# Two self-attentions on one core: ring slots of one bank with one head's maxima each, projections through the ring, one group per period

## The chip, the cores and the metric

One core of a Trainium2 chip runs the whole program: four small transformer layers, each with an attention and a feed-forward part, over 8 batches of 256 tokens with 128 channels. The core has five engines with queues of their own: TensorE (PE in the profile; its weight loads stand apart as PEld), VectorE (DVE), ScalarE (ACT), GpSimd (POOL) and SyncE (SP), which issues the transfers. They wait for one another by semaphores that are written out by hand. The metric is the device time of one execution in microseconds. The kernel before took 3694.36 us as the median of three runs (3685.41 to 3697.60).

## The reference

Only the two self-attentions are touched. Layer 0 (causal, head size 8) and the first attention of layer 1 (head size 32, where the softmax runs over all keys and the weights of future keys are set to zero afterwards) both have 16 heads over 256 tokens:

```python
# layer 0                                    # layer 1, first attention
att = q @ k.T * 8 ** -0.5                    a = softmax(q @ k.T * 32 ** -0.5)
att = where(tril(ones(T, T)), att, -inf)     mask = arange(t)[None, :] > arange(s)[:, None]
y = softmax(att) @ v                         a = a * mask
x = x + (y @ Wp.T + bp)                      x_out = x + (a @ v) @ li1_w + li1_b
```

Everything else (the cross-attentions, the feed-forward parts, the norms) is left as it is.

## The kernel before, in words

One function, `self_heads` (line 670), serves both attentions; `causal` is true for layer 0 and false for layer 1. Work comes in 32 groups (`SG`): one batch times four heads. Each head has 32 rows (partitions) of the array to itself, at 32 j to 32 j + 31 for head j of its group; in layer 0 the 8 channels of a head are padded to 32. All matmuls on data are fp32, which the trace shows as two weight loads and two matmul records each.

A group goes through these steps:

- **project** (lines 746 to 752): q, k and v of the group from the normalized tokens, into three of the four score banks; ScalarE copies them to `qkv` (line 850, or 853 to 855 with a bias).
- **max** (lines 753 to 768): the scores of three heads at once, into the three banks of the ring, one head per bank; in layer 0 a matmul of the whole array per head and token tile adds the mask (line 766). VectorE takes the row maxima (lines 875 and 877, or 880) straight from the three banks. GpSimd splits the negated maxima of a group into two bf16 pieces (`cut`, lines 931 and 933).
- **neg** (lines 769 to 775): a transpose turns the maxima into rows; VectorE copies them out (line 887).
- **scores** (lines 776 to 795): the transposed scores of all four heads into the four score banks, minus the maxima (line 788), plus the mask in layer 0 (line 793); ScalarE takes the exponentials (line 861).
- **sums** and **weigh** (lines 796 to 827): the denominators and the weighted values; VectorE divides (**take**, lines 895 and 897). In layer 1, GpSimd first multiplies the exponentials by the mask (line 954).
- **out** (lines 828 to 835): every fourth group, the output projection of one batch; VectorE adds it to the residual (line 901).

PSUM has eight banks: four for scores and projections (`sbanks`), three for the ring (`rbanks`), and one that weigh and sums share. The ring is one resource: a max step fills all three banks, a neg or an out step uses the first bank, and each waits until the step before it in the ring has been read (`ring_free`). The score banks are one resource in the same way (`s_free`): projections and scores wait for one another.

The order of all steps on all engines is one list, `heads_plan` (line 637). It holds a hand-written period of three groups, in which four max steps of three heads cover twelve heads. Each engine walks through that list and does its part of each step, so the list sets every engine's order.

Of the kernel before, what the change touches and what calls it, by code (L numbers as in the profile page):

```python
# [22 lines left out]
P = 128  # L23
# [613 lines left out]
def heads_plan():  # L637

    period = [("scores", 0, 0), ("weigh", -1, 2), ("sums", -1, 2), ("neg", 0, 1), ("project", 1, 0), ("take", -1, 2),
              ("max", 0, 3), ("scores", 0, 1), ("max", 1, 0), ("weigh", 0, 0), ("project", 1, 1), ("neg", 0, 2),
              ("sums", 0, 0), ("take", 0, 0), ("max", 1, 1), ("scores", 0, 2), ("weigh", 0, 1), ("sums", 0, 1),
              ("take", 0, 1), ("out", 0, 0), ("out", -1, 1), ("out", -1, 2), ("project", 1, 2), ("neg", 1, 0),
              ("max", 1, 2)]
    plan = []
    for r in range(-2, SG // 3 + 3):  # L650
        for kind, ahead, i in period:
            n = (4 if kind == "max" else 3) * (r + ahead) + i
            if kind == "max":
                if 0 <= 3 * n < 4 * SG:
                    plan.append((kind, n))
            elif 0 <= n < SG:
                if kind != "out":
                    plan.append((kind, n))
                elif n % 4 == 3:
                    plan.append((kind, n // 4))  # L660
    slot, ring = {}, {}
    for step in plan:
        if step[0] in ("project", "scores"):
            slot[step] = len(slot)
        elif step[0] in ("max", "neg", "out"):
            ring[step] = len(ring)
    return plan, slot, ring


def self_heads(nc, k, causal, scale, xq, xk, wq, wk, wv, qb, kb, vb, w1, b1, x, xo, later=(), loads=()):  # L670
# [6 lines left out]
    plan, slot, ring = heads_plan()  # L677
    with ExitStack() as ctx:
        def sb(name, shape, dt=F32):
# [15 lines left out]
        s_full, s_free, ring_full, ring_free, pv_done, summed, divided, o_free, kept, cut, half = sems(  # L695
            nc, ctx, "s_full", "s_free", "ring_full", "ring_free", "pv_done", "summed", "divided", "o_free", "kept",
            "cut", "half")
# [3 lines left out]
        sbanks, rbanks = k.ps[:, 0:4, :], k.ps[:, 4:7, :]  # L701
# [7 lines left out]
        def wait_filled(eng, step):  # L709
            eng.wait_ge(s_full, slot[step] + 1)  # L710

        def wait_drained(eng, step):
            eng.wait_ge(s_free, slot[step] + 1)

        def wait_ring(eng, step):
            eng.wait_ge(ring_full, ring[step] + 1)

        def wait_consumed(eng, step):
            eng.wait_ge(ring_free, ring[step] + 1)
# [3 lines left out]

        def heads(s):
            return [(i // 4, i % 4) for i in range(3 * s, min(3 * s + 3, 4 * SG))]
# [8 lines left out]
        def _(pe):  # L734
# [7 lines left out]
            for kind, n in plan:  # L742
                step = (kind, n)
                b, a = n // 4, n % 4
                if kind == "project":
                    wait(pe, s_free, slot[step])
                    pe.matmul(sbanks[:, 0, 0:S], wq[:, P * a:P * a + P], xq[:, S * b:S * b + S], start=True, stop=True)
                    pe.matmul(sbanks[:, 1, 0:S], wk[:, P * a:P * a + P], xk[:, S * b:S * b + S], start=True, stop=True)
                    for t in range(2):
                        ins = pe.matmul(sbanks[:, 2, P * t:P * t + P], xk[:, S * b + P * t:S * b + P * t + P],  # L750
                                        wv[:, P * a:P * a + P], start=True, stop=True)
                    ins.then_inc(s_full, 1)
                elif kind == "max":
                    wait_drained(pe, ("project", heads(n)[-1][0]))
                    wait(pe, ring_free, ring[step])
                    for t in range(QT):
                        nk = P * (t + 1) if causal else S
                        for u, (g, j) in enumerate(heads(n)):
                            ins = pe.matmul(rbanks[:, u, S * t:S * t + nk], q[rows(j), g % 4, P * t:P * t + P],
                                            key[rows(j), g % 4, 0:nk], start=(t == 0),  # L760
                                            stop=(t == QT - 1 and not causal))
                    if causal:
                        for t in range(QT):
                            for u in range(len(heads(n))):
                                at = S * t + P * t
                                ins = pe.matmul(rbanks[:, u, at:at + P], k.identb[:], hide[:], start=False,
                                                stop=(t == QT - 1))
                    ins.then_inc(ring_full, 1)
                elif kind == "neg":
                    pe.wait_ge(cut, 2 * n + 2)  # L770
                    wait(pe, ring_free, ring[step])
                    for t in range(QT):
                        ins = pe.transpose(rbanks[:, 0, :].bitcast(BF16)[:, P * t:P * t + P], pc[:, n % 2, t, :],
                                           k.identb[:])
                    ins.then_inc(ring_full, 1)
                elif kind == "scores":
                    wait(pe, s_free, slot[step])
                    wait_consumed(pe, ("neg", n))
# [5 lines left out]
                    for t in range(2):  # L784
                        at = 0 if t == 0 else S - W2
                        for j in range(4):
                            r = slice(SD * j, SD * j + 2)
                            ins = pe.matmul(sbanks[:, j, S * t:S * t + S - at], ones_b[r, :], neg_rows[r, n % 2, at:S],
                                            start=False, stop=(t == 1 and not causal))
                    if causal:  # L790
# [4 lines left out]
                    ins.then_inc(s_full, 1)  # L795
                elif kind == "sums":
                    wait_drained(pe, ("scores", n))
# [9 lines left out]
                elif kind == "weigh":  # L807
                    wait_drained(pe, ("scores", n))
                    wait(pe, o_free, n)
                    if n == 0 and vb is not None:  # L810
                        pe.wait_ge(row_in, 2)
                    v = qkv[:, n % 4, 2, :]
# [15 lines left out]
                elif kind == "out":  # L828
                    pe.wait_ge(o_free, 4 * n + 4)
                    wait(pe, ring_free, ring[step])  # L830
                    for t in range(QT):
                        o = rbanks[:, 0, P * t:P * t + P]
                        for a in range(4):
                            ins = pe.matmul(o, ot[:, n % 2, a, P * t:P * t + P], w1[:, a, :], start=(a == 0), stop=(a == 3))
                    ins.then_inc(ring_full, 1)

        @block.scalar
        def _(act):
# [5 lines left out]
            for kind, n in plan:  # L844
                step = (kind, n)
                if kind == "project":
                    wait(act, pv_done, n - 3)
                    wait_filled(act, step)
                    if qb is None:
                        act.activation(qkv[:, n % 4, :, :], sbanks[:, 0:3, 0:S], ACT.Copy).then_inc(s_free, 1)  # L850
                    else:
                        a = n % 4
                        act.activation(q[:, n % 4, :], sbanks[:, 0, 0:S], ACT.Identity, bias=qb[:, a:a + 1])
                        act.activation(key[:, n % 4, :], sbanks[:, 1, 0:S], ACT.Identity, bias=kb[:, a:a + 1])
                        act.activation(qkv[:, n % 4, 2, :], sbanks[:, 2, 0:S], ACT.Copy).then_inc(s_free, 1)
                elif kind == "scores":
                    wait(act, pv_done, n - 2)
                    wait(act, summed, n - 2)
                    wait_filled(act, step)
# [6 lines left out]
        def _(dve):  # L866
            for kind, n in plan:
                step = (kind, n)
                if kind == "max":
                    count, at = len(heads(n)), 3 * (n % 8)  # L870
                    if n >= 8:
                        dve.wait_ge(cut, 2 * heads(n - 8)[-1][0] + 2)
# [2457 lines left out]
```

## Time and profile before

| what | us |
|---|---|
| median of three runs | 3694.36 |
| the profiled execution, and its span | 3683.47, 3681.7 |
| layer 0's self-attention, first projection to last add | 265.58 |
| layer 1's self-attention, the same | 248.82 |

A row of a table by stretches gives, for each engine, the busy time and the number of instructions in brackets, then the granted TensorE clock as a share of full speed. A row of the timeline gives start and length in us, engine, line, operation, what it writes and reads, and how many instructions were merged into it; in square brackets the idle time of that engine before it, and who ended it. Lines of PEld are most useful for the pace of TensorE: the first weight load of a step marks where the step begins. Two rows may overlap, since matmuls are pipelined.

### The profile page before, as it was taken

The numbers are of one execution on the slowest core, as the hardware profiler recorded it, in microseconds if no ns is written. First come the engines' busy times: TensorE is split into PE (matmuls) and PEld (weight loads), VectorE is DVE, ScalarE is ACT, GpSimd is POOL, SyncE is SP. The second block draws the span as 40 slices with busy tenths as digits, with TensorE's granted clock in tenths as the row PEclk, the third lists the DMA queues.
The fourth block names the chain that finished last, engine by engine and source line by source line (L and its number), as shares of the span: only waits on it lengthen the run. The fifth ranks groups of instructions, "written<-read, shape, count | busy, mean of one in ns | idle before, by whom it ended". The sixth has DMA issues, their size and how long they took to land. (4 is left out here: it accounts for less than half of the span.)

```text
span 3681.7 us, 81479 instructions
## 1 busy us (share of the span) xinstructions
PE 3195.9 (87%) x32814; PEld 1692.8 (46%) x32814; DVE 2342.6 (64%) x4405; ACT 1847.4 (50%) x2371; POOL 1360.9 (37%) x910
## 2 busy tenths in 40 slices
PE   6898999999689837999999999986886699999985
PEld 4663333333266534555555555544553233333334
DVE  4556888888656553666555656623434576888877
ACT  2332777777433322555555555542223266777762
POOL 2001111110344351888888888872013311111003
PEclk8997999999899965999999999987887587999987
DMA  4200211110010021000000000001212132211100
GB/s 66 33 2 11 58 36 33 36 36 22 15 32 2 1 54 36 11 2 11 11 9 3 11 11 2 2 1 21 53 45 34 28 65 37 46 38 33 29 2 12
DMA packets 70470, 90.95 MB, mean 25 GB/s; under 512 B 37170, under 2 KB 51026, under 8 KB 70098
## 3 DMA queue, kind: packets, MB, share of 16 engines
q1 hardware_dynamic: 69666, 85.36, 11.4%
q8 instruction: 262, 4.29, 0.5%
q14 instruction: 110, 0.90, 0.1%
q10 hardware_dynamic: 432, 0.39, 0.0%
HBM read 35.09 MB, written 4.33 MB: 11 GB/s over the span
## 5 line engine op out<-in xcount | busy, mean ns | idle before, releaser
L2110 DVE TENSOR_REDUCE mx<-ps 128x2 f32<-128x802 f32 (+1 forms) x1372 | 1020.6, 778 | 240.7 <-PE ps L1989 220.4
L2054 ACT ACTIVATE probs<-ps 128x1024 f32<-128x1024 f32 (+1 forms) x832 | 825.8, 1024 | 196.9 <-PE ps L1974 190.5
L2495 DVE TENSOR_REDUCE mx<-ps 128x1 f32<-128x401 f32 x1024 | 534.4, 570 | 375.7 <-PE ps L2382 371.9
L2540 POOL TENSOR_TENSOR sums<-sums,probs 128x2048 f32<-128x2048 f32 x160 | 724.4, 4528 | 32.0 <-ACT probs L2466 21.0
L2382 PE MATMUL ps<-kt,qt 32*128 32x401 f32 x2048 | 542.8, 554 | 2.2 <-DVE mx L2495 2.0
L2007 PE MATMUL ps<-probs,v_cur 128*9 128x256 f32 x6656 | 543.6, 398 | 0.4 <-ACT probs L2054 0.4
L1989 PE MATMUL ps<-kt,qs 48*128 48x401 bf16 x2048 | 481.1, 361 | 51.6 <-DVE mx L2110 35.9
L2466 ACT ACTIVATE probs<-ps 128x1024 f32<-128x1024 f32 x384 | 383.0, 1023 | 226.5 <-PE ps L2360 223.5
L2360 PE MATMUL ps<-qt,kt 32*128 32x256 f32 (+1 forms) x3328 | 443.1, 383 | 0.0
L2151 POOL CAST max_pieces<-negm 128x8 bf16<-128x8 f32 x64 | 12.1, 189 | 1070.8 <-DVE negm L2115 1070.8
L1974 PE MATMUL ps<-qs,kt 50*128 50x256 bf16 (+1 forms) x3328 | 382.4, 285 | 11.2 <-DMA qs<-max_rows 9.3
L1989 PEld LDWEIGHTS ps<-kt,qs 48*128 48x128 bf16 x2048 | 128.3, 94 | 502.3 <-DVE mx L2110 280.5
L2360 PEld LDWEIGHTS ps<-qt,kt 32*128 32x128 f32 (+1 forms) x3328 | 301.3, 181 | 34.1 <-issue 14.0
L2382 PEld LDWEIGHTS ps<-kt,qt 32*128 32x128 f32 x2048 | 220.5, 189 | 80.4 <-DVE mx L2495 57.6
L2401 PE MATMUL ps<-probs,v_cur 128*32 128x256 f32 (+1 forms) x3328 | 226.0, 385 | 0.9 <-ACT probs L2470 0.9
L1974 PEld LDWEIGHTS ps<-qs,kt 50*128 50x128 bf16 (+1 forms) x3328 | 165.3, 100 | 129.8 <-issue 49.4
L861 ACT ACTIVATE probs<-ps 128x768 f32<-128x768 f32 (+1 forms) x128 | 110.4, 914 | 165.3 <-PE ps L793 91.6
L2351 PE MATMUL ps<-max_rows,ones_b 2*128 2x512 bf16 (+1 forms) x896 | 191.3, 369 | 0.2
L2007 PEld LDWEIGHTS ps<-probs,v_cur 128*9 128x9 f32 x6656 | 103.0, 89 | 180.9 <-issue 126.3
L931 POOL CAST max_pieces<-mx 128x8 bf16<-128x8 f32 x64 | 14.0, 218 | 348.8 <-DVE mx L877 231.5
L2401 PEld LDWEIGHTS ps<-probs,v_cur 128*32 128x32 f32 (+1 forms) x3328 | 85.2, 109 | 117.5 <-issue 81.0
L895 DVE RECIPROCAL rden<-ps 128x256 f32<-128x256 f32 x64 | 112.3, 1755 | 40.8 <-PE ps L804 40.8
(395 smaller groups left out, 4303.4 us busy)
## 6 DMA issues: line engine op xcount, KB each, us to landing
kt<-k SPq DMA_DIRECT2D x680, 50.0 KB
ctx_s<-in_ctx_t SPq DMA_DIRECT2D x16, 400.2 KB, 4.6
ctx_s<-ctx_norm_t SPq DMA_DIRECT2D x16, 400.2 KB
kt<-k SPq DMA_DIRECT2D x24, 200.1 KB
ctx_norm_t<-ctx_norm_t SPq DMA_DIRECT2D x8, 400.2 KB, 3.7
ctx_a<-in_ctx_t SPq DMA_DIRECT2D x8, 400.2 KB
ctx_b<-in_ctx_t SPq DMA_DIRECT2D x8, 400.2 KB
qs<-q SPq DMA_DIRECT2D x12, 256.0 KB
```

The lines of the kernel that those rows point to most:

```text
L1974: ins = pe.matmul(pair[0:m, j, S * (jj // 2):S * (jj // 2) + S], kt[b % 2][rows, g, P * t:P * t + m], qs[rows, g, S * b:S * b + S], start= ...
L1989: ins = pe.matmul(bank(step, i)[:, 0:CH], qs[rows, g, tok:tok + P], kt[b % 2][rows, g, lo:lo + CH], start=True, stop=True)
L2007: ins = pe.matmul(obank[32 * jj:32 * jj + 9, :], v[0:m, b % 2, t, 9 * h:9 * h + 9], pr[0:m, u % 3, at:at + S], start=(t == 0), stop=(t == ...
L2054: act.activation(pr[0:m, u % 3, :], pair[0:m].rearrange("p a n -> p (a n)"), ACT.Exp, scale=scale).then_inc(s_free, 1)
L2110: dve.tensor_reduce(mx[:, n % 2, i0:i0 + count], src, AX_X, ALU.max).then_inc(freed(step), 1)
L2351: pe.matmul(sbanks[0:m, j, 0:S * (last + 1)], ones_b[32 * j:32 * j + 2, 0:m], neg_rows[32 * j:32 * j + 2, n % 2, :].rearrange("p (a n) -> ...
L2360: ins = pe.matmul(sbanks[0:m, j, S * i:S * i + S], kt[rows(j), n % 4, P * t:P * t + m], qt[rows(j), b % 2, a, :], start=False, stop=last)
L2382: pe.matmul(rbank(step)[:, 0:CH], qt[rows(j), b % 2, a, q:q + P], kt[rows(j), n % 4, lo:lo + CH], start=True, stop=True).then_inc(ring_ful ...
L2401: ins = pe.matmul(obank[rows(j), :], v[0:m, n % 2, t, rows(j)], pr[0:m, (NW * n + w) % NPR, j, i, :], start=(t == 0), stop=(t == KT - 1))
L2466: ins = act.activation(pr[:, u % NPR, hs, :, :].rearrange("p j i n -> p (j i n)"), sbanks[:, hs, :].rearrange("p j n -> p (j n)"), ACT.Exp ...
L2495: dve.tensor_reduce(mx[:, n % 2, at:at + 1], rbank(step)[:, 0:CH], AX_X, ALU.max).then_inc(ring_free, 1)
L2540: pool.tensor_tensor(o, o, p, ALU.add).then_inc(added, 1)
```

## The change

- The ring's three banks become three slots of one bank each, with a `full` and a `free` semaphore per bank. A step in the ring takes the next bank in turn (`ring[step] % 3`), and waits only until the step three places before it has been read.
- A max step covers one head. In layer 0 its two mask matmuls follow at once, and VectorE reduces one head at a time (two reductions in layer 0, one in layer 1).
- Projections leave the score banks and go through the ring: `qk` (q and k side by side in one bank) and `v` (another bank). The score banks hold scores alone.
- The list of steps has one group per period. The fourth head's maximum of group i + 1 comes first, then the scores of group i, the first three heads' maxima of group i + 2, then sums, neg, weigh, take and the projections.
- Scores raise `s_full` once per head; ScalarE waits for all four.

```diff
+    for i in range(-3, SG + 3):
+        steps = [("max", i + 1, 3), ("scores", i, 0), ("max", i + 2, 0), ("max", i + 2, 1), ("max", i + 2, 2),
+                 ("sums", i - 1, 0), ("neg", i + 1, 0), ("weigh", i - 1, 0), ("take", i - 1, 0), ("qk", i + 3, 0),
+                 ("v", i + 3, 0)]
+        plan += [step for step in steps if 0 <= step[1] < SG]
+        if 0 <= i - 2 < SG and (i - 2) % 4 == 3:
+            plan.append(("out", (i - 2) // 4, 0))
...
+        ring_full = sems(nc, ctx, "ring_full0", "ring_full1", "ring_full2")
+        ring_free = sems(nc, ctx, "ring_free0", "ring_free1", "ring_free2")
...
+        def rbank(step):
+            return k.ps[:, 4 + ring[step] % 3, :]
...
+        def wait_bank(eng, step):
+            wait(eng, free(step), ring[step] // 3)
...
-                if kind == "project":
-                    wait(pe, s_free, slot[step])
-                    pe.matmul(sbanks[:, 0, 0:S], wq[:, P * a:P * a + P], xq[:, S * b:S * b + S], start=True, stop=True)
-                    pe.matmul(sbanks[:, 1, 0:S], wk[:, P * a:P * a + P], xk[:, S * b:S * b + S], start=True, stop=True)
+                if kind == "qk":
+                    wait_bank(pe, step)
+                    pe.matmul(rbank(step)[:, 0:S], wq[:, P * a:P * a + P], xq[:, S * b:S * b + S], start=True, stop=True)
+                    pe.matmul(rbank(step)[:, S:2 * S], wk[:, P * a:P * a + P], xk[:, S * b:S * b + S], start=True,
+                              stop=True).then_inc(full(step), 1)
+                elif kind == "v":
+                    wait_bank(pe, step)
...
                 elif kind == "max":
-                    wait_drained(pe, ("project", heads(n)[-1][0]))
-                    wait(pe, ring_free, ring[step])
+                    wait_consumed(pe, ("qk", n, 0))
+                    wait_bank(pe, step)
                     for t in range(QT):
                         nk = P * (t + 1) if causal else S
-                        for u, (g, j) in enumerate(heads(n)):
-                            ins = pe.matmul(rbanks[:, u, S * t:S * t + nk], q[rows(j), g % 4, P * t:P * t + P],
-                                            key[rows(j), g % 4, 0:nk], start=(t == 0),
-                                            stop=(t == QT - 1 and not causal))
+                        ins = pe.matmul(rbank(step)[:, S * t:S * t + nk], q[rows(u), n % 4, P * t:P * t + P],
+                                        key[rows(u), n % 4, 0:nk], start=(t == 0), stop=(t == QT - 1 and not causal))
                     if causal:
                         for t in range(QT):
-                            for u in range(len(heads(n))):
-                                at = S * t + P * t
-                                ins = pe.matmul(rbanks[:, u, at:at + P], k.identb[:], hide[:], start=False,
-                                                stop=(t == QT - 1))
-                    ins.then_inc(ring_full, 1)
+                            at = S * t + P * t
+                            ins = pe.matmul(rbank(step)[:, at:at + P], k.identb[:], hide[:], start=False,
+                                            stop=(t == QT - 1))
+                    ins.then_inc(full(step), 1)
...
                     if causal:
-                        dve.tensor_reduce(mx[:, at:at + count, 0], rbanks[:, 0:count, 0:P], AX_X, ALU.max,
-                                          negate=True).then_inc(half, 1)
+                        dve.tensor_reduce(mx[:, at, 0:1], rbank(step)[:, 0:P], AX_X, ALU.max, negate=True).then_inc(half, 1)
```

First place: TensorE in layer 0, from one scores step to the next step that isn't max or scores. Before, with the max step of three heads ahead (line 759 the passes of the heads, 766 their masks, 782, 788 and 793 the scores, 816 weigh):

```order
L759 MATMUL ps<-qkv 128x128 x3
L759 MATMUL ps<-qkv 128x256 x3
L766 MATMUL ps<-maskb,identb 128x128 x6
L782 MATMUL ps<-qkv 128x256 x4
L782 MATMUL ps<-qkv 128x128 x4
L788 MATMUL ps<-max_rows,ones_b 128x256 x4
L788 MATMUL ps<-max_rows,ones_b 128x128 x4
L793 MATMUL ps<-maskb_t,identb 128x128 x8
L816 MATMUL ps<-probs,qkv 32x256 x4
```

Now, in the same place, the fourth head, the scores (779, 785, 792), and the first of three heads that follow one another (759 the passes, 764 the masks):

```order
L759 MATMUL ps<-qkv 128x128
L759 MATMUL ps<-qkv 128x256
L764 MATMUL ps<-maskb,identb 128x128 x2
L779 MATMUL ps<-qkv 128x256 x4
L779 MATMUL ps<-qkv 128x128 x4
L785 MATMUL ps<-max_rows,ones_b 128x256 x4
L785 MATMUL ps<-max_rows,ones_b 128x128 x4
L792 MATMUL ps<-maskb_t,identb 128x128 x8
L759 MATMUL ps<-qkv 128x128
L759 MATMUL ps<-qkv 128x256
L764 MATMUL ps<-maskb,identb 128x128 x2
```

A run of six pass instructions and then six masks has become runs of two and two: the array changes between the rows of one head and the whole array for every head, where it did so once for three.

Second place: TensorE in layer 1, one period. Before (747 to 750 the projection, 773 neg, 821 and 825 weigh, 804 sums):

```order
L747 MATMUL ps<-xt,wq_89 128x256
L748 MATMUL ps<-xkt,wk_90 128x256
L750 MATMUL ps<-wv_91,xkt 128x128 x2
L773 MATMUL ps<-identb,max_pieces 128x128 x2
L759 MATMUL ps<-qkv 128x256 x6
L782 MATMUL ps<-qkv 128x256 x8
L788 MATMUL ps<-max_rows,ones_b 128x256 x8
L821 MATMUL ps<-probs,qkv 32x128 x4
L825 MATMUL ps<-probs_kept,qkv 32x128 x8
L804 MATMUL ps<-probs,ones_f 32x256 x8
```

Now (745 to 751 the projection, 771 neg, 822 and 826 weigh):

```order
L759 MATMUL ps<-qkv 128x256 x2
L779 MATMUL ps<-qkv 128x256 x8
L785 MATMUL ps<-max_rows,ones_b 128x256 x8
L759 MATMUL ps<-qkv 128x256 x6
L804 MATMUL ps<-probs,ones_f 32x256 x8
L771 MATMUL ps<-identb,max_pieces 128x128 x2
L822 MATMUL ps<-probs,qkv 32x128 x4
L826 MATMUL ps<-probs_kept,qkv 32x128 x8
L745 MATMUL ps<-xt,wq_89 128x256
L746 MATMUL ps<-xkt,wk_90 128x256
L751 MATMUL ps<-wv_91,xkt 128x128 x2
```

Without masks, all max and score passes of a period stand in one run, with no matmul of the whole array between them; the projection has moved behind weigh.

## Rows read from the trace of the kernel before

**Rows 1.** Busy time by stretch: both stages, then three groups of each.

```profile
42.79:308.37 265.58, 232.67 (x3265) 171.60 (x3264) 140.71 (x190) 84.21 (x161) 19.77 (x69) 0.96 0.19 24
1016.16:1264.98 248.82, 214.07 (x3008) 162.60 (x3008) 154.78 (x147) 87.97 (x96) 107.88 (x140) 0.97 0.04 11
151.79:174.85 23.06, 21.46 (x312) 16.00 (x311) 13.25 (x19) 7.87 (x15) 1.36 (x6) 1.00 0.01 2
1120.80:1142.94 22.14, 19.85 (x287) 15.20 (x287) 14.60 (x15) 8.25 (x9) 8.79 (x12) 1.00 0.01 2
```

**Rows 2.** Waits from 100 to 250 us: total, times, longest.

```profile
PEld ps L759 <- ACT qkv L855: 13.0, 13, 1.3
```

**Rows 3.** Timeline in layer 0: weight loads, where each step of TensorE begins.

```profile
150.01 1.86 PEld L834 LDWEIGHTS ps<-wp_pad,ot 128*128 128x128 f32 x16 [0.20 <-issue]
...
159.27 0.30 PEld L747 LDWEIGHTS ps<-xt,wq_pad 128*128 128x128 f32 x2 [0.20 <-ACT probs L861]
...
160.78 0.53 PEld L759 LDWEIGHTS ps<-qkv 32*128 32x128 f32 x12
161.64 0.34 PEld L766 LDWEIGHTS ps<-maskb,identb 128*128 128x128 bf16 x6 [0.33 <-issue]
162.11 0.74 PEld L782 LDWEIGHTS ps<-qkv 32*128 32x128 f32 x16
...
163.79 0.56 PEld L759 LDWEIGHTS ps<-qkv 32*128 32x128 f32 x12 [0.21 <-issue]
...
165.12 0.59 PEld L816 LDWEIGHTS ps<-probs,qkv 128*32 128x32 f32 x16
165.91 0.30 PEld L747 LDWEIGHTS ps<-xt,wq_pad 128*128 128x128 f32 x2 [0.20 <-issue]
```

**Rows 4.** Timeline in layer 0: the last max step, which has two heads.

```profile
290.72 0.55 PEld L759 LDWEIGHTS ps<-qkv 32*128 32x128 f32 x8 [0.69 <-issue]
...
291.93 0.74 PEld L782 LDWEIGHTS ps<-qkv 32*128 32x128 f32 x16
```

**Rows 5.** Timeline in layer 1: matmuls where a max step meets a scores step.

```profile
1129.95 0.92 PE L759 MATMUL ps<-qkv 32*128 32x256 f32 x9
1130.51 0.48 PE L782 MATMUL ps<-qkv 32*128 32x256 f32 x1
1130.71 0.39 PE L759 MATMUL ps<-qkv 32*128 32x256 f32 x3
```

**Rows 6.** Timeline in layer 1: where steps begin, and one reduction.

```profile
1120.80 0.30 PEld L747 LDWEIGHTS ps<-xt,wq 128*128 128x128 f32 x2 [0.44 <-ACT probs L861]
...
1122.30 0.74 PEld L759 LDWEIGHTS ps<-qkv 32*128 32x128 f32 x12
...
1123.57 1.76 DVE L880 TENSOR_REDUCE mx<-ps 128x6 f32<-128x1536 f32 x1 [0.51 <-PE ps L759]
...
1125.44 0.77 PEld L759 LDWEIGHTS ps<-qkv 32*128 32x128 f32 x12 [1.02 <-issue]
...
1126.54 0.16 PEld L821 LDWEIGHTS ps<-probs,qkv 128*32 128x32 f32 x8 [0.33 <-issue]
...
1127.34 0.30 PEld L747 LDWEIGHTS ps<-xt,wq 128*128 128x128 f32 x2 [0.20 <-issue]
...
1128.64 0.21 PEld L773 LDWEIGHTS ps<-identb,max_pieces 128*128 128x128 bf16 x2
...
1128.95 0.59 PEld L804 LDWEIGHTS ps<-probs,ones_f 128*32 128x32 f32 x16
...
1129.95 0.74 PEld L759 LDWEIGHTS ps<-qkv 32*128 32x128 f32 x12 [0.41 <-ACT qkv L850]
```

**Rows 7.** Groups of instructions by line and shape: VectorE's maxima in layer 0.

```profile
L877 DVE TENSOR_REDUCE mx<-ps 128x3 f32<-128x768 f32 x42 | 39.8, 948 | 0.0
...
L875 DVE TENSOR_REDUCE mx<-ps 128x3 f32<-128x384 f32 x42 | 23.4, 556 | 61.7 <-PE ps L766 61.7
```

**Rows 8.** Timeline in layer 0: one long idle time of TensorE.

```profile
125.28 0.42 PE L804 MATMUL ps<-probs,ones_f 128*32 128x128 f32 x1 [4.95 <-issue]
```

More of the change, by code:

```diff
@@ L637, in heads_plan @@
 def heads_plan():
[L644 to L648, printed above, removed]
-    plan = []
[L650 to L661, printed above, removed]
+    plan = []
+    for i in range(-3, SG + 3):
[5 more added lines that the diff above has]
+            plan.append(("out", (i - 2) // 4, 0))
+    ring = {}
     for step in plan:
-        if step[0] in ("project", "scores"):
-            slot[step] = len(slot)
-        elif step[0] in ("max", "neg", "out"):
+        if step[0] in ("max", "neg", "out", "qk", "v"):
             ring[step] = len(ring)
-    return plan, slot, ring
+    return plan, ring
 def self_heads(nc, k, causal, scale, xq, xk, wq, wk, wv, qb, kb, vb, w1, b1, x, xo, later=(), loads=()):
-    plan, slot, ring = heads_plan()
+    plan, ring = heads_plan()
     with ExitStack() as ctx:
@@ L776, in _ @@
+                    ins.then_inc(full(step), 1)
                 elif kind == "scores":
-                    wait(pe, s_free, slot[step])
-                    wait_consumed(pe, ("neg", n))
+                    wait(pe, s_free, n)
+                    wait_consumed(pe, ("neg", n, 0))
                     for t in range(2):
@@ L789, in _ @@
                                             start=False, stop=(t == 1 and not causal))
+                            if t == 1 and not causal:
+                                ins.then_inc(s_full, 1)
                     if causal:
@@ L794, in _ @@
                                                 stop=(t == 1))
-                    ins.then_inc(s_full, 1)
+                                if t == 1:
+                                    ins.then_inc(s_full, 1)
                 elif kind == "sums":
-                    wait_drained(pe, ("scores", n))
+                    wait_drained(pe, n)
                     wait(pe, o_free, n)
@@ L829, in _ @@
                     pe.wait_ge(o_free, 4 * n + 4)
[L830 removed]
+                    wait_bank(pe, step)
                     for t in range(QT):
[L832 removed]
+                        o = rbank(step)[:, P * t:P * t + P]
                         for a in range(4):
                             ins = pe.matmul(o, ot[:, n % 2, a, P * t:P * t + P], w1[:, a, :], start=(a == 0), stop=(a == 3))
[L835 removed]
+                    ins.then_inc(full(step), 1)
         @block.scalar
@@ L919, in _ @@
             pool.wait_ge(masks, 3)
-            done = 0
-            for kind, n in plan:
+            for step in plan:
+                kind, n, u = step
                 if kind == "max":
-                    while done < SG and (4 * done + 3) // 3 == n:
-                        g = done
-                        wait_consumed(pool, ("max", n))
+                    if u == 3:
+                        g = n
+                        wait_consumed(pool, step)
                         if g >= 2:
-                            wait_ring(pool, ("neg", g - 2))
-                        at = 4 * g % 24
+                            wait_ring(pool, ("neg", g - 2, 0))
+                        at = 4 * (g % 6)
                         neg = mx[:, at:at + 4, :].rearrange("p j q -> p q j")
```

98 lines of the change are left out of this document (50 added, 48 removed).

## The prediction, on record before the run

> **What bounds the kernel now.** I read the busy time by stretch first. The change touches two stages, 265.58 us in layer 0 and 248.82 us in layer 1, 514 of 3682 us; the rest keeps its code. In three groups of layer 0 TensorE is busy for 21.46 of 23.06 us and VectorE for 13.25; in layer 1 it is 19.85 and 14.60 of 22.14 [rows 1]. So TensorE sets both paces, and VectorE, ScalarE and GpSimd have room. The waits say how much of TensorE's idle time a better order could give back: its largest wait for another engine in 150 us of layer 0 is 13.0 us, for ScalarE's copy of a projection [rows 2]. The clock is granted at 0.96 and 0.97 over the stages and 1.00 in the middle, that is 2.4 GHz [rows 1].
>
> Then I took the timeline of weight loads, since the time from one step's first load to the next one's is what the step costs TensorE. In layer 0 [rows 3]: a max step of three heads 160.78 to 162.11, 1.33 us (0.86 of passes, then 0.47 with six masks); scores 162.11 to 163.79, 1.68; weigh 165.12 to 165.91, 0.79, and the same for sums, which has as many passes of the same widths; q, k and v 159.27 to 160.78, 1.51; out 1.86, once in four groups. A neg step costs 0.31 (1128.64 to 1128.95, in layer 1) [rows 6]. A group has 4/3 of a max step: 1.77 + 1.68 + 1.58 + 0.31 + 1.51 = 6.85. Three groups and one out make 22.4 of the 23.06 us measured. The sum of steps thus explains the pace, and only 0.65 us of three groups are waits.
>
> **The change, part by part.** *One head per max step, layer 0.* The dear question is what a step with one head costs, which the trace doesn't have. It has one with two heads: 290.72 to 291.93, 1.21 us [rows 4], against 1.33 with three. Dropping a head thus saves 0.12 us, two masks' worth, and nothing of the passes: heads on different rows of the array run beside one another, and the four passes of one head take as long as those of three. So one head costs 1.21 - 0.12 = 1.09. Part of that is fixed: the 0.33 us that the weight loads sit idle between passes and masks [rows 3]. A period has four such steps, 4.36 us where 1.77 stood. The bounds: 1.21 if the last head saves nothing (+14 us in all), and a third of 1.33, 0.44, if successive heads ran beside one another. I take 1.09, next to the two-head row, since masks of the whole array stand between one head's passes and the next head's.
>
> The group becomes 4.36 + 1.68 + 1.58 + 0.31 + 1.51 = 9.44; three groups with an out 30.18, against 23.06: +7.12, or +2.37 per group. This already spends the waits that the new order may remove. Are there new ones? Within a period VectorE gets 4 pairs of reductions. From the two rows of three heads (384 elements 556 ns, 768 elements 948 ns) a reduction is 164 ns and 1.02 ns per element [rows 7], so 295 and 425 ns for one head's two, 2.9 us per group, where 4/3 of 1.50 us made 2.0. Its 13.25 us of three groups become 16 of 30: no bound. Each bank is asked for again three ring steps later, and a head's reduction (0.72) is shorter than the next head's step (1.09), so the ring stays ahead of TensorE; neg follows sums, when the first of the three heads has long been read. ScalarE's copies come a whole scores step before the next use. The moved projection issues the same four matmuls and one ScalarE instruction more (without a bias, two copies for one). I cost these at nothing; without the cover each would be a wait like the 13.0 us in 150 [rows 2], some 0.6 us a group.
>
> Of 32 groups about 29 run at this pace (the first lack scores, the last lack projections and further heads): 29 x 2.37 = 69. The start has three head steps ahead of the first scores in place of one step, 2 x 1.09 = 2. Against it stands one idle time of 4.95 us at 120 to 125 us, for which the profile names no engine [rows 8]; I give half a chance that it stays away, -2.5. Layer 0: +68.
>
> *One head per max step, layer 1.* Here no mask divides the heads. At 1129.95 a max step starts, and at 1130.51 a pass of the scores on the free rows runs ahead of the last three max passes at 1130.71 [rows 5]. So a period's run of max and score passes is not a sum but a race of four row groups, each with four max and four score passes. What can hold it is the third head of group i + 2, which takes the bank of the fourth head of group i + 1. That one's passes begin with the period; VectorE starts 1.27 us after the step's first load (1122.30 to 1123.57 for the same passes) [rows 6], reduces 512 elements in 0.164 + 1.02 x 0.512 = 0.69, and TensorE may go on after another 0.1 (1125.33 to 1125.44): 2.06. Its own step then costs 1.10 until the columns of sums may start (1125.44 to 1126.54), sums 1.00 (1128.95 to 1129.95), neg 0.31, weigh 0.80 (1126.54 to 1127.34), the projection 1.50 (1120.80 to 1122.30) [rows 6]. That is 6.77 per group, and 20.31 + 1.86 = 22.17 with the out, against 22.14 [rows 1]. What the order gains in overlap goes into this one wait. I take 0 for the stage, with 0.3 us a group, 9 us, to either side: bounded below by the wait gone (2.06 back to the 1.10 of a step that nothing holds, -0.96 x 29 = -28) and above by serial heads, next.
>
> The Trainium skill, on its page "TensorE: Matmul & The Clock Gate", section "The mechanism" of the part on packing small matmuls, says that matmuls start and end strictly in program order, only weight loads being pulled ahead. The row at 1130.51 shows a matmul of a later step ahead of three earlier ones, so in this case the measurement decides; by the rule, layer 1 would come out as in the second rival below.
>
> *Four rises of `s_full` per scores step, and six ring semaphores for two:* a later start of ScalarE's exponentials at most, which TensorE needs only a period later; 0.
>
> **Sum.** 3683.47 + 68 + 0 = 3751 on the profiled execution's own footing, which lies 11 us under the median of the runs. Runs of the changed kernel may stand either way, so I take the middle: 3757.
>
> **The rivals.**
> 1. *Heads overlap everywhere, and the kernel is faster.* If TensorE took the next head's passes on its own rows while the masks of the head before it are pending, four heads would cost 4 x 0.44 as before, the waits of layer 0 would go (0.65 x 29/3 = 6) and, with the wait for the third head hidden, layer 1 would give its 28: 3683 - 34 + 6 = 3655. For it: the overlap of [rows 5]. Against it: the weight loads sit idle for 0.33 us ahead of the masks, in every such step [rows 3, 4]. It decides from a one-head step under (4.36 - 2.37) / 4 = 0.50 us in layer 0. Chance 0.07.
> 2. *Heads in strict program order in layer 1.* Then the two heads that I let run beside the scores cost their own passes, 1.10 - 0.33 = 0.77 each: 1.54 x 29 = +45, 3802. Against it: [rows 5]. Chance 0.13.
> 3. *No change that can be told.* Layer 0 loses less than half (a one-head step of 0.6 us) and layer 1 gains its bound: 3683 + 12 - 9 + 6 = 3692. Chance 0.05.
> 4. *The clock.* One head's passes use a quarter of the rows; if the granted clock fell to half (1.2 GHz) for a fifth of layer 0's stage, 29 x 9.44 / 5 = +55: 3812. Nothing in the stage shows it: the clock is 1.00 where TensorE has work [rows 1]. Chance 0.04.
>
> **How the numbers follow.** The forecast has 0.71. Its own range is 3735 to 3780: 9 us for layer 1, 6 for the one-head step (0.05 x 4 x 29), 5 for the footing. The range of 3720 to 3802 takes in the second rival's lower part and, towards the bottom, a layer 1 that gains most of its bound. About 0.3% (11 us) can be told from no change. Slower by more than that: 0.71 + 0.13 + 0.04 = 0.88. Within: 0.05. Faster: 0.07.
>
> **What would show it.** In layer 0 of the new profile, the first weight loads of two successive heads should stand 1.09 us apart, with about 0.3 us of idle weight loads ahead of each head's masks, three groups with an out should take 30.2 us, and the stage 334. In layer 1, score passes should begin before the fourth head's passes are over, the third head should be released by VectorE about 2.1 us after the period's start, and the stage should take 240 to 258 us. I am wrong if heads in layer 0 stand closer than 0.6 us, if a wait for a bank shows up in every period there, or if layer 1's heads follow one another without overlap.

## The result, and the profile after

The changed kernel takes 3790.19 us as the median of four runs (3767.01 to 3793.39) against 3689.89 for the kernel before (3684.84 to 3697.60): a ratio of 1.0256, 95% interval 1.0210 to 1.0303. The profiled execution took 3793.39 us against 3683.47, 109.9 more. From the first projection to the last add, layer 0's stage went from 265.58 to 372.74 us (+107.2) and layer 1's from 248.82 to 240.18 (-8.6); what lies between, behind and ahead, whose code is unchanged, took 11 us more, less than the runs of one kernel differ. The direction came out as predicted, and, nearly, the cost of the steps at full clock; the size did not, since the clock fell as well: layer 0's stage was to take 334.

The busy time of the changed kernel by stretch, in the columns of [rows 1]: layer 0's stage, its first 50 us and the rest of it, one period that has an out, a run of three heads and the stretch right behind it, and layer 1's stage.

```profile
43.06:415.80 372.74, 366.25 (x3265) 235.68 (x3264) 162.02 (x360) 84.73 (x161) 19.83 (x69) 0.82 0.14 17
43.06:93.30 50.24, 50.16 (x228) 32.16 (x228) 11.16 (x34) 8.19 (x17) 5.42 (x10) 0.50 0.53 60
93.30:415.80 322.50, 316.08 (x3038) 203.52 (x3037) 150.86 (x327) 76.54 (x144) 14.42 (x59) 0.87 0.08 10
216.56:227.49 10.93, 10.93 (x115) 7.83 (x114) 4.96 (x11) 3.32 (x8) 0.45 (x2) 1.00 0.01 1
141.25:144.45 3.20, 3.20 (x20) 1.89 (x18) 1.25 (x4) 1.51 (x2) 0.00 (x0) 1.00 0.00 0
144.55:147.96 3.41, 3.41 (x35) 1.57 (x36) 1.01 (x4) 0.00 (x0) 0.00 (x0) 0.50 0.00 0
1124.81:1364.99 240.18, 232.10 (x3008) 176.66 (x3008) 163.81 (x232) 90.13 (x128) 109.13 (x140) 0.98 0.04 12
```

Read the clock, third from the end. Layer 0's stage has a mean of 0.82, where [rows 1] had 0.96. It begins with 50 us at 0.50, that is 1.2 GHz, in which TensorE is busy for 50.16 us; later the clock falls again and again, as at 144.55, right behind a run of three heads without a gap. Added up from the clock's records in the trace, 133.8 us of the stage ran at 1.2 GHz, against 19.2 before. Layer 1's clock is as it was.

The kernel before begins this stage at 1.2 GHz, too, but its clock rises after 9 us, and inside the stage it falls only once, from 123.41 to 133.65, in the idle time of [rows 8]:

```profile
42.79:51.70 8.91, 7.71 (x35) 6.04 (x34) 1.43 (x2) 1.39 (x4) 0.00 (x0) 0.50 0.53 60
123.41:133.65 10.24, 7.32 (x49) 5.37 (x53) 3.78 (x5) 1.11 (x3) 0.00 (x0) 0.50 0.54 61
```

The Trainium skill, page "TensorE: Matmul & The Clock Gate", section "Why this matters for your kernels", has the clock fall after idle gaps between bursts of matmuls. The fall in the kernel before agrees, with 4.95 us of idle time at it. The rows at 141.25 and 144.55 disagree: TensorE was busy throughout the first and lost the clock behind it. The clock falls 20 times in the changed kernel's stage, and 19 of these falls are of this kind: TensorE has no idle time in the 6 us ahead of them. Only the last, at the end of the stage, follows idle time.

The timeline of weight loads of the changed kernel in layer 0, two heads at 1.2 GHz, then a period at 2.4 GHz (759 passes, 764 masks, 779 scores, 804 sums, 771 neg, 817 weigh, 745 projection, 835 out):

```profile
83.05 0.92 PEld L759 LDWEIGHTS ps<-qkv 32*128 32x128 f32 x4 [0.20 <-issue]
84.63 0.13 PEld L764 LDWEIGHTS ps<-maskb,identb 128*128 128x128 bf16 x2 [0.65 <-issue]
84.95 0.92 PEld L759 LDWEIGHTS ps<-qkv 32*128 32x128 f32 x4 [0.20 <-issue]
...
216.56 0.52 PEld L759 LDWEIGHTS ps<-qkv 32*128 32x128 f32 x4
217.41 0.11 PEld L764 LDWEIGHTS ps<-maskb,identb 128*128 128x128 bf16 x2 [0.33 <-issue]
217.63 0.74 PEld L779 LDWEIGHTS ps<-qkv 32*128 32x128 f32 x16
...
219.21 0.52 PEld L759 LDWEIGHTS ps<-qkv 32*128 32x128 f32 x4
220.06 0.11 PEld L764 LDWEIGHTS ps<-maskb,identb 128*128 128x128 bf16 x2 [0.33 <-issue]
220.28 0.52 PEld L759 LDWEIGHTS ps<-qkv 32*128 32x128 f32 x4
...
222.41 0.59 PEld L804 LDWEIGHTS ps<-probs,ones_f 128*32 128x32 f32 x16
223.20 0.11 PEld L771 LDWEIGHTS ps<-identb,max_pieces 128*128 128x128 bf16 x2 [0.20 <-issue]
223.41 0.59 PEld L817 LDWEIGHTS ps<-probs,qkv 128*32 128x32 f32 x16
224.20 0.30 PEld L745 LDWEIGHTS ps<-xt,wq_pad 128*128 128x128 f32 x2 [0.20 <-issue]
...
227.49 0.52 PEld L759 LDWEIGHTS ps<-qkv 32*128 32x128 f32 x4
```

Compare [rows 3]: three heads took 1.33 us together; now each takes 1.07 (219.21 to 220.28), with the idle 0.33 ahead of its own masks. At the half clock a head takes 1.90 us (83.05 to 84.95).

VectorE's maxima in layer 0, by line and shape, against [rows 7]:

```profile
L881 DVE TENSOR_REDUCE mx<-ps 128x1 f32<-128x256 f32 x128 | 53.1, 415 | 0.0
L880 DVE TENSOR_REDUCE mx<-ps 128x1 f32<-128x128 f32 x128 | 37.3, 292 | 144.2 <-PE ps L764 144.2
```

VectorE waits for TensorE's masks, 144.2 us in all, so it is no bound. The waits from 100 to 250 us name no engine that holds TensorE for long either; the wait of [rows 2] is gone, and the largest of TensorE's own is the idle time ahead of masks:

```profile
PEld ps L764 <- issue: 18.8, 53, 0.6
```

Layer 1 of the changed kernel, one period (884 is the maximum, 826 the kept part of weigh):

```profile
1206.71 0.48 PE L759 MATMUL ps<-qkv 32*128 32x256 f32 x1
1206.73 0.49 PE L779 MATMUL ps<-qkv 32*128 32x256 f32 x3
1207.04 0.37 PE L759 MATMUL ps<-qkv 32*128 32x256 f32 x1
...
1207.95 0.69 DVE L884 TENSOR_REDUCE mx<-ps 128x2 f32<-128x512 f32 x1 [0.63 <-PE ps L759]
...
1208.66 0.82 PEld L759 LDWEIGHTS ps<-qkv 32*128 32x128 f32 x6
...
1209.81 0.59 PEld L804 LDWEIGHTS ps<-probs,ones_f 128*32 128x32 f32 x16 [0.33 <-issue]
1210.81 0.11 PEld L771 LDWEIGHTS ps<-identb,max_pieces 128*128 128x128 bf16 x2 [0.41 <-issue]
1211.03 0.16 PEld L822 LDWEIGHTS ps<-probs,qkv 128*32 128x32 f32 x8
...
1211.82 0.30 PEld L745 LDWEIGHTS ps<-xt,wq 128*128 128x128 f32 x2 [0.20 <-issue]
...
1213.33 0.18 PEld L759 LDWEIGHTS ps<-qkv 32*128 32x128 f32 x1
```

Scores (779) start 0.02 us behind the fourth head's first pass and run between its others, as in [rows 5]. VectorE ends that head's maximum at 1208.64, and the third head's loads follow at 1208.66, 1.95 us after the period's start. The period is 6.62 us (1206.71 to 1213.33).

### The profile page after: what moved, and what is told of

It reads as the page before. It is cut to its first block and busy times, and to the rows that moved or that the text cites. A ratio compares the mean times of both kernels' runs of the same rounds, so it can differ in the third digit from the quotient of the medians.

```text
span 3791.3 us, 82108 instructions
## 1 busy us (share of the span) xinstructions
PE 3360.1 (89%) x32814; PEld 1780.6 (47%) x32814; DVE 2373.1 (63%) x4660; ACT 1850.4 (49%) x2403; POOL 1362.9 (36%) x910
## 5 line engine op out<-in xcount | busy, mean ns | idle before, releaser
L759 PE MATMUL ps<-qkv 32*128 32x256 f32 (+1 forms) x1024 | 224.1, 393 | 0.6 <-DVE mx L884 0.6
L759 PEld LDWEIGHTS ps<-qkv 32*128 32x128 f32 x1024 | 134.6, 195 | 24.9 <-issue 4.0
```

Of the source, the lines that this page charges most:

```text
L759: ins = pe.matmul(rbank(step)[:, S * t:S * t + nk], q[rows(u), n % 4, P * t:P * t + P], key[rows(u), n % 4, 0:nk], start=(t == 0), stop=(t ...
```

## The experiments

All but the last three are single executions with a profile; the rows show layer 0's stage unless said otherwise.

**Three heads at once.** Order, ring and banks of the changed kernel, but in layer 0 the first three heads' passes are issued side by side, then their masks:

```diff
+                    if causal and u in (1, 2):
+                        continue
+                    heads = [("max", n, h) for h in ((0, 1, 2) if causal and u == 0 else (u,))]
...
                     for t in range(QT):
...
+                        for head in heads:
```

> The changed kernel, but in layer 0 the first three heads' passes of a period are issued side by side, and their six masks after them; the fourth head, the ring and the period stay. Theory (one-head steps split by masks cost 1.07 us each and pull the clock down): a period loses 3 x 1.07 - 1.33 = 1.9 us at full clock, 9.1 to 7.2 us without an out; layer 0's stage falls from 373 to 260-280 us, its mean granted clock rises from 0.82 to 0.93 or more. Rival (the ring with projections in it, or the new order, costs the time and the clock): the stage stays above 330 us and the clock below 0.88.

```profile
42.77:319.56 276.79, 259.95 (x3265) 182.69 (x3264) 153.41 (x360) 84.48 (x161) 19.84 (x69) 0.95 0.18 23
```

The stage falls by 96 us and the clock returns; the kernel took 3694.07 us beside 3679.84 for the one before. So three single heads in a row cost most of what was lost (96 of 107 us), not the ring, the projections' place or the order of the period. The fourth head is still alone, and two idle times of TensorE without a named engine stand in the stage, as in [rows 8] (2.32 and 4.41 us); with each of them the clock falls.

**No masks in the maxima.** The mask matmuls of the max steps are left out in the changed kernel; the maximum is then over the masked keys of the diagonal tile, too, which the softmax divides out again:

```diff
-                    if causal:
-                        for t in range(QT):
-                            at = S * t + P * t
-                            ins = pe.matmul(rbank(step)[:, at:at + P], k.identb[:], hide[:], ...
```

> The changed kernel without the mask matmuls of the max steps in layer 0 (the maxima are then taken over masked keys of the diagonal tile too, which shifts the softmax and leaves its value); the scores keep their masks. Theory: with no matmul of the whole array between heads they run side by side as in layer 1; the period without an out is 6.4 to 7.0 us, the stage 235 to 260 us, the clock 0.93 or more. Rival (each one-head step costs by itself): the two masks alone are saved, 0.12 us a head, so the stage stays above 340 us.

```profile
42.74:284.23 241.49, 228.13 (x3009) 167.50 (x3008) 153.22 (x360) 84.41 (x161) 19.86 (x69) 0.97 0.20 26
```

Without whole-array matmuls between them heads overlap, and the same order beats the kernel before: 3640.80 us beside 3679.84. Three heads in a row take 0.88 us here (157.35 to 158.23):

```profile
157.35 0.54 PEld L759 LDWEIGHTS ps<-qkv 32*128 32x128 f32 x12
158.23 0.59 PEld L799 LDWEIGHTS ps<-probs,ones_f 128*32 128x32 f32 x16 [0.33 <-issue]
```

**Masks in layer 1.** The reverse: two mask matmuls of zeros after each head in layer 1, too.

```diff
-                    if causal:
-                        for t in range(QT):
+                    for t in range(QT):
...
-            ... fill=MASKED, ...
+            ... fill=MASKED if causal else 0.0, ...
```

> The changed kernel with two added mask matmuls of zeros per one-head step in layer 1, as layer 0 has them. Theory: heads can't run side by side any more; a one-head step costs about 1.25 us, the period without an out goes from 6.61 to about 10 us, the stage from 240 to 335 us at full clock, and more (350 to 400) if the clock falls as in layer 0. Rival (only the added columns cost): 8 x 0.056 = 0.45 us a period, stage about 255 us, clock unchanged at 0.98.

Layer 1's stage:

```profile
1110.29:1479.67 369.38, 362.74 (x3264) 242.00 (x3264) 170.88 (x232) 90.39 (x128) 108.75 (x140) 0.88 0.03 8
```

240.2 became 369.4, and its clock fell from 0.98 to 0.88. The loss of layer 0 can be made in layer 1 by masks alone: here, too, the clock falls with TensorE busy, 11 times, where layer 1 of the changed kernel has no such fall.

Layer 0 of this run is the changed kernel's, unaltered, and so shows how far one execution differs from another:

```profile
42.93:401.73 358.80, 352.31 (x3265) 228.24 (x3264) 161.97 (x360) 84.63 (x161) 19.82 (x69) 0.86 0.14 18
```

It takes 358.8 us for 372.7, with 102.8 us at 1.2 GHz for 133.8. Most of the difference is at the start, where the clock rises at 65.6 instead of 93.3; behind that there are 18 falls without idle time for 19.

**Maxima on all rows.** Each head's passes use all 128 rows, with a `q` that is zero outside the head's rows. ScalarE writes four more copies per group for it.

```diff
-                        ins = pe.matmul(rbank(step)[:, S * t:S * t + nk], q[rows(u), n % 4, P * t:P * t + P],
+                        lhs, rhs = (qz[:, n % 4, u, :], key[:, n % 4, :]) if causal else ...
```

> The changed kernel, but in layer 0 each head's max passes use all 128 rows: a copy of q per head with zeros in the other heads' rows (four more ScalarE copies per group). Heads still follow one another with their masks. Theory that the clock falls because few rows work: the clock is 0.93 or more, a one-head step costs about 0.76 us (no change of rows, so no 0.33 us ahead of the masks), the period without an out about 7.9 us and the stage 270 to 300 us. Rival (the clock falls with heads that follow one another, whatever their rows): the step is 0.76 us too, but the clock stays below 0.88 and the stage is 310 us or more.

```profile
46.39:353.62 307.23, 285.58 (x3265) 218.84 (x3264) 161.62 (x360) 141.08 (x289) 19.84 (x69) 0.98 0.16 20
```

Heads are as serial as before, and yet the clock stays at 0.98. The idle 0.33 ahead of masks is gone, and a head takes 0.82 us. The stage is 7 us above the range expected: a head takes 0.06 us more than reckoned, and the first head waits for ScalarE's copies (0.33 us in the period measured). This run left two suspects for the clock: the passes on a quarter of the rows, or the idle times at the changes. The next four separate them.

**Heads on the same rows, without masks.** All four heads' maxima come from the first head's rows (heads 1 to 3 have no maxima of their own), so that heads are serial with no change of rows between them.

```diff
+                        r = rows(0 if causal else u)
-                        ... q[rows(u), n % 4, P * t:P * t + P], key[rows(u), n % 4, 0:nk] ...
+                        ... q[r, n % 4, P * t:P * t + P], key[r, n % 4, 0:nk] ...
```

> As the kernel without masks in the max steps, but in layer 0 all four heads' max passes use the 32 rows of head 0 (so the maxima of heads 1 to 3 are left out, and head 0's stand in for them). The passes then follow one another on a quarter of the rows, with no matmul of the whole array and no idle time between heads. Theory (the clock falls because few rows work): the mean clock of layer 0's stage is 0.90 or less, though TensorE is busy all the time; the period without an out is about 8.5 us at full clock, the stage 300 us or more. Rival (the clock falls because of the idle time at each change between passes and masks): the clock is 0.94 or more, as with the heads side by side, and the stage 285 us or less.

```profile
43.11:320.83 277.72, 271.21 (x3009) 206.68 (x3008) 161.92 (x360) 84.54 (x161) 19.84 (x69) 0.95 0.18 23
```

The mean clock stayed at 0.95, where my theory that passes on a quarter of the rows lower it said 0.90 or less. But a head took less than I had reckoned, 0.72 us, so the run of three was shorter than in the changed kernel. And the theory isn't refuted: five times the clock falls with TensorE busy and no change of rows between heads, once behind these six microseconds:

```profile
60.57:66.57 6.00, 6.00 (x62) 4.96 (x65) 2.68 (x11) 2.63 (x5) 1.66 (x3) 1.00 0.53 61
66.57:69.98 3.41, 3.41 (x35) 1.71 (x28) 0.98 (x4) 0.00 (x0) 0.00 (x0) 0.50 0.55 69
```

Idle time at changes can't be the cause of these.

**The same with masks on the same rows** (three quarters of each mask are left out):

```diff
+                            ins = pe.matmul(rbank(step)[:, at:at + P], k.identb[r, :], hide[r, :], start=False, ...
```

> As the kernel with all heads' max passes on the first 32 rows (stage 277.7 us, period 7.68, clock kept), and with the two masks of each head back, but on the same 32 rows (so three quarters of each mask is left out, and the array does not change its rows between passes and masks). If the clock fell in the changed kernel because every head brings changes between a row group and the whole array, with their idle times, it stays here: under 30 us at the half clock in layer 0's stage, a period of 8.0 to 8.4 us, stage 285 to 300. If work on 32 rows for 3 us on end is enough once masks are among it, over 60 us at the half clock and a stage over 320.

```profile
43.02:373.86 330.84, 323.52 (x3265) 237.36 (x3264) 161.88 (x360) 84.65 (x161) 19.68 (x69) 0.85 0.16 19
```

The clock falls to 0.85 with no change of rows and no idle time between heads, 0.82 us each:

```profile
222.82 0.52 PEld L760 LDWEIGHTS ps<-qkv 32*128 32x128 f32 x4
223.37 0.31 PEld L765 LDWEIGHTS ps<-maskb,identb 32*128 32x128 bf16 x2
223.64 0.52 PEld L760 LDWEIGHTS ps<-qkv 32*128 32x128 f32 x4
```

**Changes with full passes.** The kernel with maxima on all rows, but masks on the head's 32 rows (three quarters left out), which brings the changes and the idle 0.33 back:

```diff
-                            ins = pe.matmul(rbank(step)[:, at:at + P], k.identb[:], hide[:], start=False,
+                            ins = pe.matmul(rbank(step)[:, at:at + P], k.identb[rows(u), :], hide[rows(u), :], ...
```

> As the kernel with the maxima's passes on all 128 rows (stage 307.2 us, period 8.49, 13.7 us at the half clock), but with each head's masks on the head's 32 rows (three quarters of each mask left out), so that every head brings the changes between a row group and the whole array back. A head's step goes from 0.82 to 1.05 to 1.15 us and the period to 9.2 to 9.8. If idle time at the changes is enough to lower the clock, over 60 us at the half clock in layer 0's stage, which then takes over 350 us. If it takes the changes together with passes on a quarter of the rows, under 30 us at the half clock and a stage of 315 to 340.

```profile
46.51:376.31 329.80, 307.56 (x3265) 211.47 (x3264) 161.89 (x360) 141.23 (x289) 19.85 (x69) 0.96 0.15 19
```

A head takes 1.07 us, as in the changed kernel, yet the clock is 0.96. The changes cost time, 0.25 us a head, but by themselves not the clock. (The period came out at 8.80 to 9.09, under the range expected.)

**One more pass per head.** The kernel with heads on the same rows and no masks, with a pass of 128 columns repeated for each head:

```diff
+                        if causal and t == 0:
+                            pe.matmul(rbank(step)[:, 0:P], q[r, n % 4, 0:P], key[r, n % 4, 0:P], start=True, ...
```

> As the kernel with all heads' max passes on the first 32 rows and without masks (stage 277.7 us, period 7.68, 0.72 us per head, 25.1 us at the half clock), with one pass of 128 columns more per head on the same 32 rows (the first token tile's scores count twice in the maximum, and heads 1 to 3 have no maxima of their own). A head's step goes to 0.90 to 1.0 us, the period to 8.4 to 8.8. If it is the length of the work on a quarter of the rows that lowers the clock, over 60 us at the half clock in layer 0's stage and a stage over 330. If it takes the masks among the passes, under 30 us at the half clock and a stage of 300 to 315.

```profile
43.19:370.96 327.77, 319.61 (x3265) 245.31 (x3264) 162.03 (x360) 84.61 (x161) 19.83 (x69) 0.90 0.16 19
```

Without masks in the max steps the clock falls to 0.90; all that was added is work on the same 32 rows. (The stage stayed 2 us under the 330 expected.) Side by side (three heads in a row at full clock, by their weight loads; us at 1.2 GHz added up from the clock's records; falls of the clock with no idle time of TensorE in the 6 us ahead of them):

| kernel | rows of a pass | three heads | clock | at 1.2 GHz | falls without idle | stage |
|---|---|---|---|---|---|---|
| changed kernel | 32, serial | 3.20 | 0.82 | 133.8 | 19 | 372.7 |
| masks on the same rows | 32, serial | 2.60 | 0.85 | 97.7 | 15 | 330.8 |
| one more pass | 32, serial | 2.83 | 0.90 | 68.3 | 14 | 327.8 |
| same rows, no masks | 32, serial | 2.16 | 0.95 | 25.1 | 5 | 277.7 |
| three heads at once | 32, three beside one another | 1.30 | 0.95 | 26.9 | 0 | 276.8 |
| changes with full passes | 128 | 3.20 | 0.96 | 26.0 | 0 | 329.8 |
| maxima on all rows | 128 | 2.61 | 0.98 | 13.7 | 0 | 307.2 |

The clock falls with TensorE busy where heads follow one another on 32 rows each, seldom where the run of three takes 2.16 us, often where it takes 2.60 to 3.20, and never in a kernel whose passes fill the rows, however long the run. The last three kernels, the kernel before and the one without masks have nothing but the low clock at the start of the stage and falls with 1.6 us or more of idle time just ahead. Each kernel was profiled once, and the two profiles of the changed layer 0 differ by 31 us at 1.2 GHz: the order of the first three rows is not settled by this, the column of falls is clear.

**The old order without masks, timed.** The kernel before without its mask matmuls in the max step (line 766), to see what of the gain is the order's:

> The kernel before (three-bank ring, period of three groups) without the mask matmuls of the max steps in layer 0. Theory: the masks cost 0.47 us of each max step of three heads, 4/3 x 0.47 = 0.63 us a group, 18 us over 29 groups; about 3672 against 3690 (ratio 0.995); layer 0's stage 247 us. The changed kernel without masks then stays 10 us or more faster, from layer 1 (240 against 249) and from the one-group period. Rival (all that the kernel without masks gains comes from the masks): this one is as fast, within 5 us of it.

```profile
43.02:290.03 247.01, 211.20 (x3009) 159.83 (x3008) 140.65 (x190) 84.21 (x161) 19.74 (x69) 0.96 0.19 25
```

3665.05 us (3657.05 to 3692.17), ratio 0.9959 [0.9934, 0.9983] to the kernel before (3686.31). By their profiles, the masks cost layer 0's stage 265.6 - 247.0 = 18.6 us in the old order and 372.7 - 241.5 = 131.2 in the new.

**The new order without masks, timed.**

> The changed kernel without masks in the max steps of layer 0, once more and timed. One look gave 39 us less than the kernel before on the same chip; layer 0's stage was 24 us and layer 1's 11 us shorter. Theory: 30 to 45 us faster, ratio 0.988 to 0.992.

3653.79 us (3649.16 to 3661.38), ratio 0.9912 [0.9884, 0.9941]: 0.9% under the kernel before, and 11 us under the old order without masks, where the rival said within 5; the two sets of runs overlap a little. The profiles put this gain in layer 1 (240.0 us for 249.6); layer 0's stage takes 245.3, in the execution above 241.5, beside 247.0 in the old order.

**Layer 0 as before, layer 1 as changed, timed** (layer 0 calls the old functions):

> Layer 0's attention with the plan, ring and max steps of the kernel before, layer 1's with those of the changed kernel. Theory: layer 0's stage back at 258 to 266 us with a clock of 0.95 or more, layer 1's at 240 us; the program 9 us faster than before, ratio 0.9965 to 0.9985. Rival (what layer 1 gains is lost again behind it): ratio 1.000 within 0.001.

3674.23 us (3657.41 to 3700.48), ratio 0.9965 [0.9940, 0.9989]: the change is a gain in layer 1, a small one. The profile, of the slowest of the twelve runs, has layer 1's stage at 240.1 us, as expected, but layer 0's above the 258 to 266 expected and its clock below 0.95:

```profile
42.92:317.80 274.88, 242.15 (x3265) 177.83 (x3264) 140.73 (x190) 84.21 (x161) 19.75 (x69) 0.92 0.19 23
```

42.8 us of it ran at 1.2 GHz; one of its falls stands in an idle time of 4.76 us like that of [rows 8].

## Why the prediction was right, and where it was too small

- **What bounds the stages.** Right. In the changed period TensorE is busy for all of 10.93 us, VectorE for 4.96.
- **The range.** The median, 3790, lies above the forecast's own range (3735 to 3780). The wide range (3720 to 3802) takes it in only because it was drawn up to the second rival's time, heads in program order in layer 1, which did not happen: that is luck.
- **One head's step.** Right: 1.07 us at full clock for 1.09. The runs show what is in it: 0.72 of serial passes, 0.10 for two masks on the same rows (0.82), 0.25 for the changes between a head's rows and the whole array (1.07).
- **The rest of the group.** Over-sized. A period with an out was to take 9.44 + 1.86 = 11.30; it takes 10.93. Scores are 1.58 for 1.68, neg 0.21 for 0.31 (whose price came from layer 1), projection and out 3.29 for 3.37 (1.86 is the length of out's row; from its first load to the next step's it is 1.78, 150.01 to 151.79), the heads 4.28 for 4.36. A third of a microsecond over 29 groups makes the 68 us about 58.
- **The clock: the step that failed.** I took the full clock for granted, "the clock is 1.00 where TensorE has work", and gave the fourth rival 0.04. The rows at 1.00 were of heads that run three beside one another; they said nothing of serial ones. Nor does the sentence hold for the kernel before as a whole: its stage begins with TensorE busy for 7.71 of 8.91 us at 0.50. The runs showed 133.8 us at 1.2 GHz instead. A head takes 1.90 us at 1.2 GHz and 1.07 at 2.4; at that ratio the 133.8 us would have taken 75, the stage 314, and before's by the same reckoning 257: an estimate of +57 for the steps, in keeping with the 58 above, and +50 for the clock, of 107. The rival's +55, on top of the forecast's own steps, was near it.
- **Why it falls.** Shown: serial passes on 32 rows are needed for a fall with TensorE busy (the kernels with all rows have none), the changes and their idle times are neither needed nor enough, and more work on 32 rows brings more falls without masks (14 for 5). The changed kernel has no more passes than the kernel with 5 falls; its run of heads is longer by masks and changes. What in such a run counts is not shown. At 1.2 GHz a head takes 1.90 for 1.07 us, so the runs of heads grow longer when the clock is low; that this keeps it low for the first 50 us is argued, not shown, and in the other execution of the same layer 0 it rose after 23.
- **Layer 1.** The mechanism was right: the third head waits for VectorE, 1.95 us for 2.06. The period is 6.62 for 6.77, and the stage lost 8.6 us where I took 0, at the edge of my 9 either way; neg (0.22 for 0.31) and this wait are the terms that were too dear. Over 29 groups the 0.15 us make 4.4 of the 8.6; where the rest went was not traced.
- **The other rivals.** The second, program order, is refuted once more: scores run between the passes of a head issued ahead of them. The first needed a one-head step under 0.50 us and the third one of 0.6; it takes 1.07.
- **Costed at nothing.** Waits of the ring, VectorE's and ScalarE's work: right, TensorE has 6.5 us of idle time in the stage, most of it at the end. VectorE's reductions took 292 and 415 ns for 295 and 425.
- **The long idle time.** That of [rows 8] did not come back in this profile, but times of 1.7 to 4.8 us like it stand in most of the experiments, at other places and with no engine named. What it is stays open.

## What to carry to other kernels

Price a step that is cut into serial pieces at the clock that its pieces will get, not at the one the uncut step had: look in the trace for a stretch that works as the new one will, and where there is none, give the lower clock a real chance. Heads on row groups run beside one another as long as no matmul of the whole array stands between them, so group such matmuls, or do without: here the mask need not be in the maximum at all, and that was worth more (21 us in the old order) than the order of the steps (11 us without masks).

## What the runs showed of the hardware

- TensorE busy for 50.16 of 50.24 us was granted 1.2 GHz throughout, with heads' passes one after another on 32 of 128 rows, and the clock fell 19 times later with TensorE never idle ahead of it. The same passes on all 128 rows ran at 0.98 over the stage, without such a fall.
- Three heads on different rows take 1.30 us with their masks behind all three, 0.88 without masks, and 3.20 with each head's whole-array masks behind it.
- Going from passes on a head's 32 rows to masks on all 128 leaves the weight loads idle for 0.33 us, and so does going from passes on 128 rows to masks on 32; a head's step costs 0.25 us more by it.
